# Graph attention on one core: 4 KB half tiles, wide tables, and a prologue conversion on GpSimd

**Profile.** How to read it: one execution, slowest core, us unless ns; L and a number is a source line. 1 busy time by engine, 2 the same in 40 slices (tenths; PEclk the granted TensorE clock), 3 DMA queues, 4 the chain that set the end, 5 groups by cost and what they waited for, 6 DMA issues and landing times.

```text
span 316.6 us, 6921 instructions
## 1 busy us (share of the span) xinstructions
PE 269.1 (85%) x2230; PEld 225.2 (71%) x2230; DVE 266.6 (84%) x606; ACT 239.3 (76%) x297; POOL 95.7 (30%) x164
## 2 busy tenths in 40 slices
PE   0689859489699988998999889989998897999991
PEld 0678537357577877876788778877886786788880
DVE  2988858799999899779988899799779994999934
ACT  4199779999988788778887887797778965976211
POOL 0504111212224362316342632163223621500202
PEclk9999978959999999999999999999999999899997
DMA  7999983987979999999999999999999999930101
GB/s 226 237 289 241 278 207 98 220 213 194 224 183 252 303 269 263 299 269 262 272 285 298 257 275 299 270 265 278 302 272 254 258 295 263 228 78 1 32 1 35
DMA packets 31646, 71.61 MB, mean 226 GB/s; under 512 B 4880, under 2 KB 5008, under 8 KB 31632
## 3 DMA queue, kind: packets, MB, share of 16 engines
q1 hardware_dynamic: 20752, 36.85, 47.4%
q0 software_dynamic: 10240, 33.56, 39.6%
q10 hardware_dynamic: 640, 1.05, 1.0%
HBM read 69.34 MB, written 2.10 MB: 226 GB/s over the span
## 4 chain that ended last, share of the span: by engine, by line
DMA 31%; PE 22%; ACT 18%; DVE 15%; issue 9%; SPq 1%; POOL 1%; ACTq 1%; POOLq 0%; DVEq 0%
DMA raw<-in_adj 30%; PE ps L926 9%; PE ps L928 9%; ACT adj L392 7%; ACT lo_mask L354 4%; ACT BD L369 3%; DVE BD L650 3%; PE ps L862 2%; DVE lo_mask L605 2%; DVE lo_mask L613 2%; PE ps L887 2%; DVE hi_mask L616 2%; DMA x_sb<-in_x 2%; DVE stats L489 1%; DVE AT L478 1%
## 5 line engine op out<-in xcount | busy, mean ns | idle before, releaser
L926 PE MATMUL ps<-BD,hi_mask 128*128 128x258 f16 x1024 | 235.7, 276 | 26.1 <-DVE hi_mask L616 18.9
L928 PE MATMUL ps<-BD,lo_mask 128*128 128x258 f16 x1024 | 235.6, 278 | 0.0
L926 PEld LDWEIGHTS ps<-BD,hi_mask 128*128 128x128 fp8e4 x1024 | 101.8, 99 | 48.9 <-issue 33.9
L392 ACT ACTIVATE adj<-raw 128x2048 fp8e4<-128x2048 int32 x59 | 111.6, 1903 | 32.5 <-DMA raw<-in_adj 31.1
L806 POOL DMA_DIRECT2D raw<-in_adj x128 | 75.2, 591 | 181.7 <-ACT adj L392 147.8
L928 PEld LDWEIGHTS ps<-BD,lo_mask 128*128 128x128 fp8e4 x1024 | 101.1, 99 | 16.0
L354 ACT ACTIVATE lo_mask<-s_bc,H 128x512 int8 (+1 forms) x96 | 76.6, 855 | 5.2 <-PE ps L928 5.2
L605 DVE TENSOR_SCALAR lo_mask<-s_bc,nt_col 128x512 uint8<-128x512 f32 (+1 forms) x160 | 74.9, 533 | 1.3 <-PEq L907 1.3
L478 DVE STREAM_TRANSPOSE AT<-adj 128x512 uint32<-128x512 uint32 x64 | 44.9, 702 | 11.6 <-ACT adj L392 11.4
L613 DVE SCALAR_TENSOR_TENSOR lo_mask<-AT,lo_mask 128x512 uint32<-128x512 uint32 x64 | 43.4, 678 | 13.4 <-ACT lo_mask L354 12.6
L616 DVE SCALAR_TENSOR_TENSOR hi_mask<-AT,lo_mask 128x512 uint32<-128x512 uint32 x64 | 45.1, 705 | 2.2
(11 more groups left out here) (91 smaller groups left out, 94.2 us busy)
## 6 DMA issues: line engine op xcount, KB each, us to landing
raw<-in_adj SPq DMA_DIRECT2D x128, 256.0 KB, 10.8
raw<-in_adj POOLq DMA_DIRECT2D x128, 256.0 KB, 8.2
out<-res SPq DMA_DIRECT2D x32, 64.0 KB, 9.1
x_sb<-in_x ACTq DMA_DIRECT2D x8, 128.0 KB, 4.4
x_sb<-in_x SPq DMA_DIRECT2D x8, 128.0 KB, 4.8
small<-in_weights SPq DMA_DIRECT2D x1, 132.5 KB, 3.3
```

The costliest lines, as they stand in the source:

```text
L392: nc.scalar.activation(adj8[:, u % RING, :], raw[:, u % RING].rearrange("p s j -> p (s j)"), ACT.Sign, saturate=False).then_inc(raw_conver ...
L926: T.matmul(ps[:, g, 0:2 * PAD], his[:, k, P * g:P * g + P], tables[:, K * c + k, 0], start=first, stop=final)
L928: last = T.matmul(ps[:, 4 + g, 0:2 * PAD], los[:, k, P * g:P * g + P], tables[:, K * c + k, 1], start=first, stop=final)
```

**Timings so far.**

| what | before |
|---|---|
| median of 3 runs | 318.87 us (317.64 to 320.2) |
| the profiled execution: its own time | 318.31 us |
| the profiled execution: its span | 316.6 us |
| TensorE busy | 269.1 us (85%) |
| VectorE busy | 266.6 us (84%) |
| ScalarE busy | 239.3 us (76%) |
| GpSimd busy | 95.7 us (30%) |
| bytes moved, mean rate | 71.61 MB, 226 GB/s |
| chain that ended last, largest share | loads of the adjacency matrix, 30% |

**Computes.**

```python
h = jnp.maximum(_layernorm(x, axis=-1), 0.0)
H = h @ W_w.T + W_b
e = (H @ a_src)[:, None] + (H @ a_dst)[None, :] + a_b
e = jnp.where(adj_matrix == 0, -jnp.inf, e)
e = jnp.where(e >= 0, e, NEG_SLOPE * e)
attn = jax.nn.softmax(e, axis=1)
return x + attn @ H
```

**Change tried.** A unit now holds half of the 512 rows (two of every four) of a strip and one of the four interleaved rows of each group for all chunks, so each partition reads two runs of 4 KB instead of four of 2 KB; a step then needs all eight units of its strip, and the loop turns the unit eight ahead. Units 0, 2, 4 and 6 are converted by GpSimd (to 63 or 64, of which only the masked bits count) and 1, 3, 5 and 7 by ScalarE. The tables are made by VectorE's f32 products, one wide ScalarE copy to f16 and one wide VectorE subtraction a chunk, and in the building steps ScalarE makes 2 or 3 of the four sign passes instead of 1 or 2. The products lie in the space of `xn`.

```diff
...
+    EDGE_LESS = 63.0
...
-    DVE_HALVES = (0, 2)
+    POOL_HALVES = (0, 2, 4, 6)
...
-    OF_DVE = len(DVE_HALVES)
+    OF_POOL = len(POOL_HALVES)
...
-    LEAD_UNITS = 5
-    EARLY = LEAD_UNITS + RING
+    EARLY = 8 + RING
...
+    BUILD_SIGNS = (2, 3)
+    PRODS = 3
...
-    AHEAD = 8 + DIVIDE + LEAD_UNITS + RING
+    AHEAD = 16 + DIVIDE + RING
+    FULL = C - -(-AHEAD // 8)
...
-    FULL = C - -(-STORED // 8)
...
-    adj_q = adj.rearrange("(i c a k) (q e j) -> c e k q a i j", i=Q, c=C, a=B, k=K, q=Q, e=2)
+    adj_q = adj.rearrange("(h i c a k) (q j) -> c k h q a i j", h=2, i=2, c=C, a=B, k=K, q=Q)
...
-        raw = sb("raw", [P, RING, Q, 512], i32)
+        raw = sb("raw", [P, RING, 2, 1024], i32)
...
+        prod = xn[:].rearrange("p t f -> p (t f)")[:, 0:PRODS * 2 * K * PAD].rearrange(
+            "p (r x k f) -> p r x k f", r=PRODS, x=2, k=K)
...
-        dve_converted = sem("dve_converted")
+        pool_converted = sem("pool_converted")
...
+        prod_ready = sem("prod_ready")
...
         def converted(h):
...
-            of_dve = len([i for i in DVE_HALVES if i <= h])
-            return (dve_converted, of_dve) if h in DVE_HALVES else (raw_converted, h + 1 - of_dve)
+            of_pool = len([i for i in POOL_HALVES if i <= h])
+            return (pool_converted, of_pool) if h in POOL_HALVES else (raw_converted, h + 1 - of_pool)
...
-            def load(u, ss, e, k):
+            def load(h, c, k, pair):
...
-                    sp.dma_start(raw[B * q:B * q + B, u % RING], adj_q[ss, e, k, q]).then_inc(raw_in[u % RING], 16)
+                    sp.dma_start(raw[B * q:B * q + B, h % RING], adj_q[c, k, pair, q]).then_inc(raw_in[h % RING], 16)
...
-                load(h, h // 8, h % 8 // K, h % K)
+                load(h, h // 8, h % 8 // 2, h % 2)
...
-                        sp.wait_ge(raw_converted, 8 * m + (r - RING + 1 - OF_DVE))
-                        load(r, m + r // 8, r % 8 // K, r % K)
+                        sp.wait_ge(raw_converted, 8 * m + (r - RING + 1 - OF_POOL))
+                        load(r, m + r // 8, r % 8 // 2, r % 2)
...
-                    sp.wait_ge(raw_in[i], FILL * (EARLY // RING))
-                    sp.wait_ge(raw_by_pool[i], FILL * (EARLY // RING))
+                    sp.wait_ge(raw_in[i], FILL * 3)
+                    sp.wait_ge(raw_by_pool[i], FILL * 3)
...
                 with sp.Fori(0, C) as c:
...
-            spread_s(4)
...
             def signs_of(c, r, ss, count):
...
-            convert(4)
+            convert(5)
+            spread_s(4)
...
+            convert(7)
...
             def tables_hi(c):
...
-                for t in range(K * c, K * c + K):
-                    for part in range(2):
-                        last = nc.scalar.activation(BD[:, t, part, 0, :], H[:, t, 0:PAD], ACT.Copy,
-                                                    scale=BD_col[:, part, t:t + 1])
-                    last.then_inc(tables_hi_ready, 1)
-            act.wait_ge(H_ready, H_GROUPS)
-            act.wait_ge(BD_ready, 1)
+                act.wait_ge(prod_ready, c + 1)
+                nc.scalar.activation(BD[:, K * c:K * c + K, :, 0, :],
+                                     prod[:, c % PRODS].rearrange("p x k f -> p k x f"),
+                                     ACT.Copy).then_inc(tables_hi_ready, 1)
...
                 def bytes_of(m, r):
...
-                    u = r + LEAD_UNITS
-                    act.wait_ge(raw_in[u % RING], m * (2 * FILL) + FILL * (u // RING + 1))
-                    act.wait_ge(raw_by_pool[u % RING], m * (2 * FILL) + FILL * (u // RING + 1))
-                    act.wait_ge(halves_turned, 8 * m + (u - RING + 1))
+                    act.wait_ge(raw_in[r % RING], m * (2 * FILL) + (FILL * (r // RING) + 3 * FILL))
+                    act.wait_ge(raw_by_pool[r % RING], m * (2 * FILL) + (FILL * (r // RING) + 3 * FILL))
+                    act.wait_ge(halves_turned, 8 * m + (r + 5))
...
-                    nc.scalar.activation(adj8[:, u % RING, :], raw[:, u % RING].rearrange("p s j -> p (s j)"),
+                    nc.scalar.activation(adj8[:, r % RING, :], raw[:, r % RING].rearrange("p s j -> p (s j)"),
...
-                    signs_of(r % 8, r, m + r // 8, ACT_SIGNS[r % 2])
+                    signs_of(r % 8, r, m + r // 8, (BUILD_SIGNS if build else ACT_SIGNS)[r % 2])
                     if build and r < 7:
...
-                signs_of(1, 1, 0, ACT_SIGNS[1])
+                signs_of(1, 1, 0, BUILD_SIGNS[1])
...
-                signs_of(2, 2, 0, ACT_SIGNS[0])
+                signs_of(2, 2, 0, BUILD_SIGNS[0])
...
-                    step(C - 2, r)
+                    step(C - 2, r, turn=r < 8)
...
-            at_v = AT[:].rearrange("p x (e c) (k q a) -> p x e k q c a", e=2, k=K, q=Q)
-            def turn(parity, u):
-                V.transpose(at_v[:, parity, u // K, u % K],
-                            adj8[:, u % RING, :].bitcast(u32).rearrange("p (i c b) -> p i c b", i=Q, c=K)
-                            ).then_inc(halves_turned, 1)
+            at_v = AT[:].rearrange("p x c (k q a) -> p x k q c a", k=K, q=Q)
+            def turn(parity, r):
+                for i in range(2):
+                    last = V.transpose(at_v[:, parity, r // 2, 2 * (r % 2) + i],
+                                       adj8[:, r % RING, 1024 * i:1024 * i + 1024].bitcast(u32)
+                                       .rearrange("p (c b) -> p c b", c=C))
+                last.then_inc(halves_turned, 1)
...
-            def convert(h):
-                dve.wait_ge(raw_in[h % RING], h // RING * FILL + FILL)
-                dve.wait_ge(raw_by_pool[h % RING], h // RING * FILL + FILL)
-                if h >= RING:
-                    dve.wait_ge(halves_turned, h - RING + 1)
-                V.tensor_scalar(adj8[:, h % RING, :].bitcast(mybir.dt.uint8),
-                                raw[:, h % RING].rearrange("p s j -> p (s j)"),
-                                0.0, ONE8, ALU.not_equal, ALU.mult).then_inc(dve_converted, 1)
             def normalise(g):
...
-            convert(0)
             turn_first(0)
...
-            convert(2)
             turn_first(1)
...
+            def products(c):
+                for part in range(2):
+                    last = V.tensor_tensor(prod[:, c % PRODS, part], H[:, K * c:K * c + K, 0:PAD],
+                                           BD_col[:, part, K * c:K * c + K].unsqueeze(2).to_broadcast([P, K, PAD]),
+                                           ALU.mult)
+                last.then_inc(prod_ready, 1)
             dve.wait_ge(sbc_ready, 1)
...
+            turn_first(4)
...
-            dve.wait_ge(halves_turned, K)
-            masks_of(0, 1, AT[:, 0, 0, :])
...
-            turn_first(4)
+            turn_first(5)
+            dve.wait_ge(BD_ready, 1)
+            products(0)
+            turn_first(6)
+            turn_first(7)
+            dve.wait_ge(halves_turned, 8)
+            masks_of(0, 1, AT[:, 0, 0, :])
...
                 def tables_lo(c):
...
-                    dve.wait_ge(BD_ready, 1)
-                    for t in range(K * c, K * c + K):
-                        dve.wait_ge(tables_hi_ready, t + 1)
-                        for part in range(2):
-                            last = V.scalar_tensor_tensor(out=BD[:, t, part, 1, :], in0=H[:, t, 0:PAD],
-                                                          scalar=BD_col[:, part, t:t + 1], in1=BD[:, t, part, 0, :],
-                                                          op0=ALU.mult, op1=ALU.subtract)
-                    last.then_inc(D_ready, 1)
+                    dve.wait_ge(tables_hi_ready, c + 1)
+                    V.tensor_tensor(BD[:, K * c:K * c + K, :, 1, :],
+                                    prod[:, c % PRODS].rearrange("p x k f -> p k x f"),
+                                    BD[:, K * c:K * c + K, :, 0, :], ALU.subtract).then_inc(D_ready, 1)
...
                 def turn_next(m, parity, r):
...
-                    u = r + LEAD_UNITS
-                    if u % K == 0 and not (isinstance(m, int) and m == 0):
-                        dve.wait_ge(masks_ready, 8 * m + (u - 12))
-                    dve.wait_ge(raw_converted, 8 * m + (u + 1 - OF_DVE))
-                    turn((parity + u // 8) % 2, u % 8)
+                    if r == 8:
+                        dve.wait_ge(masks_ready, 8 * m + 8)
+                    dve.wait_ge(raw_converted, 8 * m + (r + 9 - OF_POOL))
+                    turn((parity + r // 8 + 1) % 2, r % 8)
...
                 def evict(m):
...
-                    signs_of(c, r, ss, range(ACT_SIGNS[c % 2], K)).then_inc(dve_signs, 1)
+                    signs_of(c, r, ss, range((BUILD_SIGNS if build else ACT_SIGNS)[c % 2], K)).then_inc(dve_signs, 1)
...
                     if build:
+                        if c + 2 < C:
+                            dve.wait_ge(D_ready, c)
+                            products(c + 2)
...
-                    if c % K == 0:
```

(33 more changed lines are left out.)

**Outcome.** The edit cost 4.3% of the run time.

| what | before | after |
|---|---|---|
| median (4 runs of each) | 319.4 us | 333.37 us (330.68 to 334.52) |
| ratio to before, 95% interval | | 1.0431 [1.0376, 1.0486] |
| the profiled execution: its own time, its span | 318.31 us, 316.6 us | 330.68 us, 328.9 us |
| first matmul of the first step | 46.37 us | 63.03 us |
| from there to the end of the last matmul | 263.3 us | 252.0 us |

The last three rows add up to the spans. A ratio compares the means of the runs within 1.5% of a kernel's fastest, of one session; a median is over all runs. The change is slower by 12.3 us in the profiles: 16.7 us of a later start, 11.3 us of faster steps taken off, 7.0 us of a longer end.

The account below looks back on a forecast made before the run. Adjacency loads were taken to set the pace from 100 to 260 us, with ScalarE and VectorE full in the first eight steps. Sum: 318.9 - 10 - 3 + 2 - 1, about 307 us; 8 in 10 between 297 and 317.

Parts of the forecast that it names:

- charged with 2 us: Before step 0: GpSimd's conversions stand near the path, 3 to 10 us each for 2,048 elements; 2 us added to the time.
- 10 us from the longer runs: Loop, some 45 steps: contiguous runs of 4 KB instead of 2 KB save 7 to 14 us, taken as 10.
- 3 from the table building: First eight steps: one wide ScalarE copy replaces eight, one sign pass more; worth 2 to 4 us, 3 in the sum.
- 1 from loads that end earlier against the compute: End of the loads: they finish three steps earlier against the compute, which alone gains about 1 us.
- 3.65 to 3.8: Loop: a step falls from 3.96 us to 3.65 to 3.8 us with less load time.
- 4 to 8%: Loop's adjacency loads: load time falls by 4 to 8% with the longer runs.
- the comparison of the two queues: Load queues before: q0 39.6% on 33.56 MB, q1 47.4% on 36.85 MB; 8% less time a byte where mean packet is larger.
- the three further units: Before step 0: three more units are turned, so GpSimd's conversions stand near the path; 2 us charged.
- The way to be slower: 4 KB rows bring no bandwidth, conversions near 10 us stall loads, step 0 some 7 us later: about 324 us; slower, chance 0.12.

**Why the prediction was wrong.**

The forecast was 307 us, faster than before; measured were 333.37 us, slower by 4.3%.

**The main cause: GpSimd's conversions stop VectorE.** The four conversions were charged with 2 us, on the reading that a slow engine beside the path costs only where its result or its loads come late. The duration was in the range given (3 to 10 us; 7.09 measured), but the charge was wrong by far: with the same four conversions given back to VectorE and nothing else changed, the kernel took 319.11 us in the place of 333.37, so they cost 14.3 us by the medians (12.1 between the two profiled executions, 10.8 of it before the first step). While the first, third and fourth ran, VectorE's small f32 `tensor_scalar` operations stood still, for 6.7, 5.6 and 6.8 us: a negation of 32 columns went from 0.18 to 5.81 us and ended within 0.05 us of GpSimd's instruction. Beside the second of the four none was stretched, and VectorE only waited 2.0 us for the result. That the running instruction stops VectorE, without its result being needed, is shown by three conversions of no use put into the kernel before: 342.06 us in the place of 320.13, with single VectorE operations stretched to 3.4 and 5.1 us. VectorE does the same conversion in 1.22 us, so the prologue spared VectorE some 5 us and stopped it for 19. The loads were not what held the start: VectorE was busy, its stops included, for 19.8 of the 20 us from 40 to 60 us, and eleven units had landed when the first step began.

The Trainium skill has this rule, on the page "SBUF — State Buffer", section "Who interferes with whom": GpSimd's only pair of ports is the second pair of VectorE, a lock that one instruction holds to its end, and `tensor_scalar` is among the VectorE operations that may want it. This case's traces agree for `tensor_scalar` (45.65 us against 45.61). The prediction listed GpSimd's time and left out what it does to its neighbour.

**What was right in direction and near in size: the loop.** Some 10 us from the longer runs, 3 from the table building and 1 from loads that end earlier against the compute were forecast. From the first to the last matmul the time fell by 11.3 us, from 263.3 to 252.0, and to 250.7 with VectorE converting. The eight table-building steps gave 4.3 of this; the 48 steps behind them gave 7.1, from 3.97 to 3.83 us a step, where 3.65 to 3.8 was forecast. A unit landed every 3.67 us in the place of 3.93, some 7% sooner, within the 4 to 8% that was forecast, with the DMA engines full in both (1.05 and 1.03 from 140 to 180 us). No run changed the length of the runs alone, so how much of the 7.1 us is theirs, and how much the three units more in hand, stays open. The reason given was half right: GpSimd's queue already moved the larger packets before (10,240 in both kernels), so the comparison of the two queues was one of the change itself, and only SyncE's half improved, from 47.4% of 316.6 us to 42.4% of 328.9 (150 to 139 us) for the same 36.85 MB.

**What was missed: two costs that ate this gain.** With VectorE converting, the kernel should have been the 12 us faster that the loop is; it was level with before (0.9957). First, a step now needs all eight units of its strip, and in that kernel the first step is at 52.28 us where it was 46.37: ScalarE starts on unit 7 at 46.02 us, when it has landed. The prediction named the three further units, but priced them only together with GpSimd. Second, the end: GpSimd's closing drain, the last instruction that the program's end waits for, takes 11.04 us in the place of 2.22, and the kernel waits 7 us for it after its last store. The sum had no term for it. With an earlier drain in GpSimd's idle time the changed kernel took 324.98 us, and with VectorE converting 315.35 us (ratio to before 0.9832 by two of four runs). Why the drain is longer stays open; the conversions are not the reason, since it is 11.04 us without them too. No row that was read before the prediction pointed to the drain.

**The way to be slower** that the prediction named stood at 324 us: no bandwidth, slow conversions, a first step 7 us late because GpSimd's loads stall behind them. The first step was late by 16.7 us, though the loads in the loop were faster; the loss came through VectorE and not through the loads.

In the sum: 16.7 us of later start (5.9 of it stay when VectorE converts, and 10.8 go with GpSimd's conversions), less 11.3 us in the loop, plus 7.0 us of the drain, is, but for rounding, the 12.3 us between the two spans.

**What to carry to other kernels.**

Before work is moved to GpSimd, list what VectorE does in the same stretch: where its operations are short and on the chain that sets the start, a 7 us instruction of GpSimd can cost nearly its full length (5.6 to 6.8 us here), even if nobody waits for its result. What VectorE has to do meanwhile matters: beside one of the four conversions, where it ran transposes and sums out of PSUM, nothing was stretched. Read the start, the loop and the end of a kernel as three times of their own: here an 11 us gain in the loop was hidden behind both others. Where GpSimd issues loads, look at its closing drain, and at idle time in which an earlier drain may do the same work.

**What the runs showed of the hardware that was not expected.**

- GpSimd's drain, at the end of a program in which it issued 128 loads, took 2.22 us with the old units (to within 5 ns in three kernels, two of them with added GpSimd work) and 11.04 us with the new (to within 5 ns in two, with and without GpSimd's conversions); after an earlier drain (11.42 us) the closing one took 0.56 us.
- Not all of VectorE stands still beside GpSimd. In the changed kernel transposes (0.4 us each) and sums out of PSUM (0.55 us) kept their times while a conversion ran from 28.93 to 36.03 us. With three conversions of no use added to the kernel before, an addition of two f32 inputs in SBUF took 3.40 us in the place of 0.22, but ended 2.5 us before GpSimd's instruction, and the next three operations of two inputs took 0.19 to 0.20 us beside it. The Trainium skill ("SBUF — State Buffer", section "Who interferes with whom") has a VectorE instruction with two SBUF inputs contend with a GpSimd instruction that reads SBUF; the first addition agrees in part, since it was held but not to the end, and the following ones do not.
